# Squares folded by GpSimd, half-size sums and more placements on VectorE, in an int5 scale search

**Profiler page.** One profiled execution on the slowest core, in us unless ns is written; L12 is line 12 of the kernel. 1 busy time (PEld: TensorE's weight loads), 2 busy tenths in 40 slices (PEclk: granted clock), 3 DMA queues, 4 the chain that ended last, 5 costly groups with the idle time before them and its releaser, 6 DMA issues.

```text
span 762.0 us, 8754 instructions; the slowest of 8 cores (757.6 to 762.5 us)
## 1 busy us (share of the span) xinstructions
PE 640.7 (84%) x3168; PEld 297.9 (39%) x3168; DVE 640.2 (84%) x812; ACT 580.9 (76%) x589; POOL 27.8 (4%) x48
## 2 busy tenths in 40 slices
PE   4998998887589867679999998969886778998897
PEld 1333333332143224234434443423444655654343
DVE  5687999999999798988898799999958899877352
ACT  4998899989989999999999899899655454521110
POOL 4600000000000000000000000000000000000000
PEclk9997999998999989999999999999998878999999
DMA  6972133441014203124543832571445876759520
GB/s 148 321 266 90 56 110 111 152 163 64 0 42 140 82 0 111 38 80 150 195 130 119 266 120 81 207 224 56 96 98 87 200 169 156 179 180 322 211 83 9
DMA packets 29087, 101.20 MB, mean 133 GB/s; under 512 B 4038, under 2 KB 10998, under 8 KB 23926
## 3 DMA queue, kind: packets, MB, share of 16 engines
q1 hardware_dynamic: 19686, 76.54, 31.3%
q10 hardware_dynamic: 4848, 18.88, 7.3%
q0 software_dynamic: 4512, 5.24, 4.9%
HBM read 95.24 MB, written 10.65 MB: 139 GB/s over the span
## 4 chain that ended last, share of the span: by engine, by line
PE 44%; DVE 31%; ACT 16%; issue 8%; DMA 1%; ACTq 0%; DVEq 0%
DVE errs L1727 12%; ACT w_err L1708 9%; PE half L1690 6%; PE half L1683 6%; PE bank L1243 5%; PE bank L1067 4%; PE bank L1374 4%; ACT w_int L1645 3%; PE bank L623 3%; PE half L1680 3%; PE half L1243 2%; PE half L1943 2%; PE half L1856 1%; DVE gstat L1563 1%; PE half L1795 1%
## 5 line engine op out<-in xcount | busy, mean ns | idle before, releaser
L1727 DVE TENSOR_REDUCE errs<-w_err 128x32 f32<-128x2048 f32 x128 | 286.4, 2279 | 12.8 <-ACT w_err L1708 12.1
L1708 ACT ACTIVATE w_err<-half 128x1024 f32<-128x1024 f32 x256 | 252.3, 1050 | 18.7 <-PE half L1690 16.6
L1645 ACT ACTIVATE w_int<-w_ratio 128x2048 uint8<-128x2048 f32 x120 | 232.8, 1941 | 3.4 <-DVE w_ratio L1603 3.4
L1683 PE MATMUL half<-w_int,w_err 128*128 128x512 fp8e4 x480 | 150.7, 397 | 56.5 <-ACT w_err L1708 56.2
L1690 PE MATMUL half<-w_int,w_err 128*128 128x512 fp8e4 x512 | 159.0, 393 | 1.1 <-DVE w_int L1654 1.0
L1683 PEld LDWEIGHTS half<-w_int,w_err 128*128 128x128 bf16 x480 | 38.5, 100 | 148.5 <-ACT w_err L1708 112.3
L1690 PEld LDWEIGHTS half<-w_int,w_err 128*128 128x128 bf16 x512 | 51.4, 101 | 73.2 <-issue 17.9
L1243 PE MATMUL bank<-slab,xT 128*80 128x352 f32 (+1 forms) x168 | 57.5, 473 | 3.4 <-DVE row_out L1298 2.2
L623 PE MATMUL bank<-slab,xT 128*80 128x512 f32 (+4 forms) x128 | 49.7, 523 | 1.3 <-ACT xT L581 1.3
L1374 PE MATMUL bank<-slab,hidT 128*80 128x512 f32 (+1 forms) x86 | 42.0, 613 | 0.0
L1067 PE MATMUL bank<-slab,oT 128*80 128x512 f32 x88 | 41.4, 594 | 0.5 <-ACT oT L996 0.5
(11 more groups left out here) (283 smaller groups left out, 866.3 us busy)
## 6 DMA issues: line engine op xcount, KB each, us to landing
slab<-in_moe_d SPq DMA_DIRECT2D x8, 768.0 KB, 4.6
slab<-in_moe_g SPq DMA_DIRECT2D x8, 704.0 KB, 4.4
slab<-in_moe_u SPq DMA_DIRECT2D x8, 704.0 KB, 4.4
slab<-in_L0a_wq SPq DMA_DIRECT2D x4, 1024.0 KB, 17.1
slab<-in_L0a_wo SPq DMA_DIRECT2D x4, 1024.0 KB, 8.2
slab<-in_L0f_wq SPq DMA_DIRECT2D x4, 1024.0 KB, 5.8
slab<-in_L0f_wo SPq DMA_DIRECT2D x4, 1024.0 KB, 6.0
L_pr_store<-w_nat ACTq DMA_DIRECT2D x4, 1024.0 KB, 3.9
```

Source lines behind the costliest of these rows:

```text
L1645: e.activation(c.r, c.job.v, ACT.Relu, bias=QMAX, scale=-1.0 / c.n).then_inc(q_placed.sem, 1)
L1683: e.matmul(bank, take, c.before.r[:, part].bitcast(F8), start=False, stop=True, skip_group_check=True)
L1708: e.activation(c.d[:, half * HALF:(half + 1) * HALF], halves[half][:, :], ACT.Square, bias=-c.lacks * c.n).then_inc(q_sq.sem, 1)
L1727: e.tensor_reduce(c.job.errs[:, :, c.k], by_group(c.d), AX, ALU.add).then_inc(q_read.sem, 1)
```

**Timings so far.**

- time, three runs: 762.85, 764.9, 765.84 us; median 764.9
- the profiled execution: 764.66 us; span of its slowest core 762.5 us, of all cores 757.6 to 762.5
- granted TensorE clock, mean of the slowest core: 0.952 of full speed
- busy: TensorE matmul, VectorE, ScalarE, GpSimd: 640.7, 640.2, 580.9, 27.8 us
- chain that ended last: TensorE 44%, VectorE 31%, ScalarE 16%, issue 8%
- int5 sums, first to last: about 21 to 551 us

**Computes.**

```python
def mse_quant_dequant(w):
    O, I = w.shape
    wb = w.reshape(O, I // 64, 64)
    amax = jnp.max(jnp.abs(wb), axis=-1, keepdims=True)
    base = jnp.maximum(amax, 1e-08) / QMAX                # QMAX = 15
    best_err, best_scale = jnp.full(amax.shape, jnp.inf), base
    for s in np.linspace(0.4, 1.0, 16):
        scale = base * s
        deq = jnp.clip(jnp.round(wb / scale), -QMAX, QMAX) * scale
        err = jnp.sum((deq - wb) ** 2, axis=-1, keepdims=True)
        upd = err < best_err
        best_err = jnp.where(upd, err, best_err)
        best_scale = jnp.where(upd, scale, best_scale)
    return (jnp.clip(jnp.round(wb / best_scale), -QMAX, QMAX) * best_scale).reshape(O, I)
...
h = jnp.maximum(x @ quant(w_fc).T, 0.0)
return (h * h) @ quant(w_proj).T
```

**Patch.** Candidates 0, 2, 4, ... of each job get a new step: GpSimd adds the upper 32 squares of each group of 64 to the lower 32, in place, in four instructions of 8 groups each, two after each half of the squares. VectorE's sum of such a candidate waits for the fold and reads 32 elements per group. Sums come one step later. VectorE places candidates 3, 7, 11 and 15 of all eight jobs (before: 5 and 11 of jobs 4 to 7). The interleaving tables in ORDER are new for TensorE, ScalarE and VectorE; their contents are left out here.

```diff
@@ constants
-DVE_JOBS, DVE_PLACES = range(4, 8), (5, 11)
+DVE_JOBS, DVE_PLACES = range(0, 8), (3, 7, 11, 15)
+
+FOLDED, FOLD_PIECES = range(0, 16, 2), 4
...
-DIFFER_AT, SQUARE_AT, SUM_AT = 1, 2, 3
+DIFFER_AT, SQUARE_AT, SUM_AT = 1, 2, 4
@@ signals
         q_sq = signal("q_sq")
+        q_folded = signal("q_folded")
@@ after Squared
+        class Fold(Step):
+            def __init__(self, c):
+                self.c = c
+                c.folded = q_folded.mark() if c.k in FOLDED else None
+
+            def pool(self, e):
+                c = self.c
+                if not c.folded:
+                    return
+                for half in range(2):
+                    e.wait_ge(*c.squared[half])
+                    n = FOLD_PIECES // 2
+                    for piece in range(half * n, (half + 1) * n):
+                        d = by_group(c.d[:, piece * JOBW // FOLD_PIECES:(piece + 1) * JOBW // FOLD_PIECES])
+                        low = d[:, :, 0:GROUP // 2]
+                        i = e.tensor_tensor(low, low, d[:, :, GROUP // 2:GROUP], ALU.add)
+                i.then_inc(q_folded.sem, 1)
@@ Sum.dve
-                e.wait_ge(*c.squared[1])
-                e.tensor_reduce(c.job.errs[:, :, c.k], by_group(c.d), AX, ALU.add).then_inc(q_read.sem, 1)
+                d = by_group(c.d)
+                if c.folded:
+                    e.wait_ge(*c.folded)
+                    d = d[:, :, 0:GROUP // 2]
+                else:
+                    e.wait_ge(*c.squared[1])
+                e.tensor_reduce(c.job.errs[:, :, c.k], d, AX, ALU.add).then_inc(q_read.sem, 1)
@@ int5_units
                 if c:
-                    quant.append(Squared(c))
+                    quant.extend([Squared(c), Fold(c)])
```

**Outcome.** The kernel now needs 0.78% less time.

The changed kernel took 759.55 us (median of 6 runs, 757.67 to 760.54), the kernel before 765.75 us (6 runs) beside it: a ratio of 0.9922, 95% interval 0.9901 to 0.9943. It is 6.2 us faster, 0.8%.

What follows compares the result with a forecast made beforehand. ScalarE and VectorE together were taken to bound the int5 search; ScalarE's 47 us and VectorE's 39 us of relief would shorten it by 48 us, half kept: 24 us faster, 741 us, between 722 and 762.

Steps and rivals of the forecast that it cites:

- What bounds the stage: int5 search, 21 to 551 us: ScalarE (busy 499 of 530 us) and VectorE (481) bound it together, TensorE does not.
- ScalarE falls by 47 us: int5 search: ScalarE loses 24 more placements of 1,941 ns, 47 us, and its busy time falls from 499 to 452.
- VectorE falls by 39 us: int5 search: VectorE gains 29 us of placements, saves 68 us by 64 half sums, and falls from 481 to 442.
- the way to a slower time: Search: folds delay some 370 other VectorE instructions 0.2 us each, adding 74 us; end near 800 us; chance of slower 0.11.
- GpSimd has room for the folds: int5 search: a fold piece takes 0.7 to 1.2 us, four take 3 to 5, one folded candidate per about 7.5 us.
- Half of 48 us is kept: Search shortens by 48 us to about 482; unfinished layer work moves into the last 211 us, so 24 us remain.

**Why the prediction was right in its direction and wrong in its size.**

Forecast was 741 us, 24 faster; measured was 759.55, 6.2 faster (ratio 0.9922, 0.9901 to 0.9943). The range of 722 to 762 held it, near its upper end, but the gain is a quarter of the one forecast. At 0.8% it lies within the 2% that count as the same, an outcome that had been given 0.09 against 0.80 for faster.

**What bounds the stage: right as far as the runs go.** The prediction said that ScalarE and VectorE bound the int5 search together, so that only relief of both shortens it. With the folds and half sums taken out and the placements left on VectorE the kernel took 787.45 us, with VectorE busy for 92% of the search; with the placements put back on ScalarE and the folds left in (in a version that leaves the first three folded candidates of the first job unfolded) 787.1 us, with ScalarE busy for 91%; with both parts that version took 755.0. Either part alone made the kernel slower than the 765.75 of the kernel before. Both were run in the new order of the work alone; ScalarE's same 499 us of work took 530 us of search before and 552 here, so a part of the two slow times, not sized by any run, belongs to that order or to the folds.

**ScalarE falls by 47 us: nearly right.** Its busy time over the span fell by 39.4 us, and by 39 in the search (499 to 460). The mean of 1,941 ns counted overlap: successive activations start 1.8 us apart and are each recorded as 1.9 long, and 24 times 1.8 is 43.

**VectorE falls by 39 us: the step that failed, and the main cause of the small gain.** The parts were sized rightly: a placement took 1,249 ns (1,216 forecast) and a half sum 1,212 (1,200 forecast). But VectorE's busy time fell by only 20.8 us, 640.2 to 619.4, since its other instructions grew while GpSimd folded. Those with two inputs in SBUF and 2,048 elements went from 2,282-2,292 to 2,436-2,443 ns in the mean (only some of them waited, and those by up to 0.5 us), an int16 tensor-scalar from 694 to 898. Sums, with one input, kept 2,277 ns. With no fold at all, and sums just as short, VectorE was busy for 443 us of the search, as the forecast of 442 had it. The prediction had named this only as the way to a slower time and put it at 74 us or at nothing; it was some 15 us of busy time (616.7 with the folds running, 601.8 without; the sums' waits for them are not busy time), 0.04 us for each of those instructions and not 0.2, and belonged in the sum. Its price in the end was measured: with the first three folded candidates of the first job left unfolded the kernel took 756.2 us, with the other folds still made but awaited by hardly any sum 755.0, and with no fold at all, and sums just as short, 746.0. So the running folds cost 9 to 10 us of the 18 that are missing, and the sums' waits for them about 1, which is within the spread of the runs. Between cores at the same granted clock (0.965 to 0.967) the folds cost 7 to 8 us; the rest goes with a clock that was higher without them, for which no run shows the reason. That the folds' cost comes through VectorE is read from the traces: ScalarE's busy time was 542 us with folds and without.

By the Trainium skill (SBUF — State Buffer, Who interferes with whom) a VectorE instruction with two SBUF inputs contends with a GpSimd instruction that reads SBUF, one in a two-port mode contends with GpSimd too, the one that comes second is blocked until the first is done, and tensor_reduce never contends. By these groups the trace agrees: sums kept their 2,277 ns, the others grew. One of the two-input kind that reads its first input from PSUM is the control. L703 of the kernel after, with min/median/max ns:

```profile
L703 DVE TENSOR_TENSOR row_tmp<-bank,c_cos_L0a x5: 671/677/686, 36.4 to 71.1; 80x512 f32<-80x512 f32 x5
L703 DVE TENSOR_TENSOR row_tmp<-rows,c_cos_L0f x5: 686/689/1182, 149.3 to 246.0; 80x512 f32<-80x512 f32 x5
```

From PSUM (bank) 671 to 686 ns, though folds ran during three of the five; with both inputs in SBUF (rows) up to 1,182.

**GpSimd has room for the folds: right in the mean, wrong at the start.** A fold's piece took 0.71 us at least and 0.9 in the mean, within the 0.7 to 1.2 estimated, and GpSimd was busy for a third of the time. The prediction had not looked at its queue, though: the first fold came behind 32 scaled identities, so that the first sum began at 35.25 us and not at 20.98. Of these 14 us about a third stays. With three early candidates unfolded the first sum began at 22.6 us, and in one set of runs that kernel took 755.0 us against 759.3 for the whole change. In the whole change ScalarE had waited for a free buffer of squares for only 7.9 us in all, 7 times; that it and TensorE worked on meanwhile is the likely reason, argued from this wait and not tested. The cost is 4.3 us; together with the folds' 9 to 10 it makes 13 to 14 of the missing 18.

**Half of 48 us is kept: about the right size, but by luck, since the mechanism was wrong.** With the folds' presence and the late start both taken away the kernel took 746.0 us, 19.8 below the 765.75 of the kernel before (measured in another set of runs; in the same set, cores at the same granted clock differed by 17.8), where 24 was forecast. This is the rest of the missing 18. The prediction had added up 48 us from the two engines' relief and expected half of it to come back as work of the layers after the search. But nothing moved to that last stretch, which was 211 us before and 209 or 210 in every variant looked at. The search itself got less dense: ScalarE busy for 461 of 514 us and VectorE for 443 there, 90 and 86%, instead of 94 and 91. Part of a reason can be read from the waits of ScalarE's squares for TensorE (us in all, times, longest): before, after, and with the placements put back on ScalarE and the folds left in:

```profile
ACT w_err L1708 <- PE half L1690: 15.8, 25, 1.5
```

```profile
ACT w_err L1712 <- PE half L1694: 31.0, 42, 3.9
```

```profile
ACT w_err L1712 <- PE half L1694: 25.1, 25, 3.5
```

Where VectorE places a candidate, ScalarE has no placement to do between two squares and can only wait for TensorE's difference. But with those placements back on ScalarE the waits were still 25.1 us, against 32.5 to 34.0 in the same version with the placements moved, and 15.8 before. So the moved placements make at most half of the growth. The new order of the work and the sums that come one step later are in all of these versions and were not tested alone; why the search is less dense stays open.

**What to carry to other kernels.**

When GpSimd takes work beside a busy VectorE, charge VectorE's instructions with two SBUF inputs, and its fast tensor-scalars (a placement takes 1.2 us for 2,048 elements where a sum takes 2.3), with waits for GpSimd's instructions, and put them into the sum at a moderate size, not at nothing or at the worst: here 212 us of folds added 15 us to VectorE and cost 9 to 10 us of time, 7 to 8 between cores at the same granted clock. Where two engines bound a stage together, test each half of a change alone before tuning either; here each half alone gave 787 us and both 755, in the one order of the work that was tried. When two variants are compared, compare cores of the same granted clock too. Look at what the engine that gets the new work is already doing when the first of it comes, but price a late start by what the engines behind it still wait at the end, not by its length.

**What the runs showed of the hardware that was not expected.**

- GpSimd's fold of 256 elements from 512 took 711 to 726 ns alone and up to 2,861 ns when a 2.3 us instruction of VectorE with two SBUF inputs was under way: the blocking is mutual, and the longer instruction on VectorE costs GpSimd more than the reverse. With four pieces VectorE's wait was in most cases part of one piece (1,216 to at most 1,540 ns for a placement, 692 to at most 1,261 for a 512-element step of the choice); no other number of pieces was run.
- It is no firm bound: behind the 12 folds that had piled up by 32.4 us, one 80x512 instruction with two SBUF inputs took 3.45 us in the trace of the result, while four pieces of folds began, and 0.72 in a second trace of the same kernel.

```profile
37.70 3.45 DVE L718 TENSOR_TENSOR row_out<-row_out,row_tmp 80x512 f32<-80x512 f32 x1
```

```profile
38.59 0.72 DVE L718 TENSOR_TENSOR row_out<-row_out,row_tmp 80x512 f32<-80x512 f32 x1
```

- The kernel before took 765.8 us in one set of runs and 774 to 775 in two others, the changed one 759.3 to 759.6 in both kinds. In the slower sets two or four of its eight cores had a granted clock of 0.924 to 0.935 and took 767.5 to 773.7 us, in all executions but one, and the metric is the slowest core. A ratio to a kernel run beside it holds such cores; the comparison of cores at the same clock does not.
